# Half 0 of the vision stage mixed first, expert gates on 128 rows, and other orders of loads and stores in a nine-stage kernel

## The edit

In the vision phase the second half's mixed blocks are copied by VectorE and not by ScalarE, and TensorE works in another order: both blocks of half 0, the first block of half 1, the projection of half 0, then the rest. In the joint phase two of the four loads of contexts stand behind the last stores, where it was one. In the experts phase the gates of odd experts go to rows 0 to 63 and those of even experts to rows 64 to 127 (the weights' halves swap with them, and the gates are laid out with even experts ahead of odd ones), so that one GpSimd instruction gates two experts on 128 rows; the gates come in two transfers. The first of five blocks of turned gates is copied and stored alone, the tokens of the first three groups are loaded ahead of it, and the other four blocks are stored after the first loads.

```diff
@@ ExpertWeights.load
-            sp.dma_start(self.w13[:, :, k], dram[w][:, 0:KF].rearrange("e k c -> k e c")).then_inc(landed, 16)
+            for odd in range(2):
+                sp.dma_start(self.w13[:, odd::2, (k + odd) % 2], dram[w][odd::2, 0:KF].rearrange("e k c -> k e c")).then_inc(landed, 16)
...
@@ vit_phase
+        def mixed_copied(f, q, i):
+            S = dve_s if f else act_s
+            pe.wait_ge(S.sem, S.at(f"u{f}{q}", i))
...
-            for q in F2:
-                for f in F2:
-                    mix(f, q, i)
-            for f in F2:
-                attend(f, i)
-            for f in F2:
-                turn_back(f, i)
+            mix(0, 0, i)
+            mix(0, 1, i)
+            mix(1, 0, i)
+            attend(0, i)
+            mix(1, 1, i)
+            turn_back(0, i)
+            attend(1, i)
+            turn_back(1, i)
...
+        def copy_mixed(q, i):
+            dve.wait_ge(pe_s.sem, pe_s.at(f"mixed1{q}", i))
+            for k, p in heads:
+                rows = slice(C * k, C * k + C)
+                u = dve.tensor_scalar(*mixed_rows(1, q, k, p), W.ag[rows, i:i + 1], W.ab[rows, i:i + 1], ALU.mult, ALU.add)
+            u.then_inc(S.mark(f"u1{q}"), 1)
...
             probabilities(1, i)
+            for q in F2:
+                copy_mixed(q, i)
             for f in F2:
                 dve.wait_ge(pe_s.sem, pe_s.at(f"attended{f}", i))
...
@@ joint_phase
-        for k in range(AHEAD - 1):
+        for k in range(AHEAD - 2):
             m.joint_out_weights.load_ctx(sp, m.ctx_landed, k)
         for s in range(NBP):
             store(s, NP - 1, dve_v.at(f"ctx{last_unit[s]}", NP - 1))
-        m.joint_out_weights.load_ctx(sp, m.ctx_landed, AHEAD - 1)
+        for k in range(AHEAD - 2, AHEAD):
+            m.joint_out_weights.load_ctx(sp, m.ctx_landed, k)
...
@@ experts_phase
+    def linear(e):
+        return slice(0, C) if e % 2 else slice(C, 2 * C)
...
         for s in range(R):
-            load(s, 0)
+            load_z(s, 0)
+        sp.wait_ge(act_w.sem, act_w.at("first_gates"))
+        sp.dma_start(by_block[:, 0], gT[:, 0]).then_inc(gates_stored, 16)
+        sp.wait_ge(gates_stored, 16)
+        for s in range(R):
+            load(s, 0, first=True)
+        sp.wait_ge(act_w.sem, act_w.at("gates"))
+        sp.dma_start(by_block[:, 1:GT5], gT[:, 1:GT5]).then_inc(gates_stored, 16)
+        sp.wait_ge(gates_stored, 32)
...
-            pe.matmul(ps[0:k, b, 0:N], w[0:C], z[s][0:C], start=True, stop=True)
-            pe.matmul(ps[0:k, b + 1, 0:N], w[C:2 * C], x, start=True, stop=True).then_inc(pe_u.mark(f"up{n}"), 1)
+            pe.matmul(ps[0:k, b, 0:N], w[plain_rows], z[s][plain_rows], start=True, stop=True)
+            pe.matmul(ps[0:k, b + 1, 0:N], w[gated_rows], x, start=True, stop=True).then_inc(pe_u.mark(f"up{n}"), 1)
...
-                pool.tensor_tensor(gz[s][low, 2 * k:2 * k + 2].rearrange("c e (j p) -> c e j p", j=JG),
-                                   z[s][low].rearrange("c (j p) -> c j p", j=JG).unsqueeze(1).broadcast_to([C, 2, JG, TM]),
-                                   gate_rows[s][low, :, 2 * k:2 * k + 2].rearrange("c j e p -> c e j p"), ALU.mult).then_inc(pool_g.mark(f"g{s}{k}"), 1)
+                pool.tensor_tensor(gz[s][:, k].rearrange("c (j p) -> c j p", j=JG), z[s][:].rearrange("c (j p) -> c j p", j=JG),
+                                   gate_rows[s][:, :, k], ALU.mult).then_inc(pool_g.mark(f"g{s}{k}"), 1)
```

More of the change, by code:

```diff
@@ L346 @@
     KT = HID - KF
-    LOADS = 8
+    LOADS = 10
     def __init__(self, nc, stack, landed, dram):
@@ L679, in vit_phase @@
     X4 = [m.vit_x[:, G * f:G * (f + 1)] for f in F2]
-    fq = [f"{f}{q}" for q in F2 for f in F2]
     both = lambda *names: [f"{n}{f}" for n in names for f in F2]
-    pe_s = Steps(nc, m.whole, "vit_pe", ["h_turned0", "t_proj0", "h_turned1", "scores0", "t_proj1", "scores1"] + [f"mixed{x}" for x in fq] + both("wide", "attended")
+    pe_s = Steps(nc, m.whole, "vit_pe", ["h_turned0", "t_proj0", "h_turned1", "scores0", "t_proj1", "scores1"]
+                 + ["mixed00", "mixed01", "mixed10", "wide0", "mixed11", "attended0", "wide1", "attended1"]
                  + ["f_turned0", "mlp10", "f_turned1", "mlp20", "mlp11", "mlp21"])
-    act_s = Steps(nc, m.whole, "vit_act", ["ha0", "hb0", "t0", "ha1", "hb1"] + both("exp") + [f"u{x}" for x in fq] + both("wide")
+    act_s = Steps(nc, m.whole, "vit_act", ["ha0", "hb0", "t0", "ha1", "hb1"] + both("exp") + ["u00", "u01"] + both("wide")
                   + ["std_f0", "hf0", "std_f1", "gelu0", "hf1", "gelu1"])
@@ L689, in vit_phase @@
     soft = lambda f: [f"{n}{f}" for n in ("rsum", "rrecip", "probs", "probs_t")]
-    dve_s = Steps(nc, m.whole, "vit_dve", both("x_bo") + ["max0", "minus0", "t1"] + soft(0) + ["max1", "minus1"] + soft(1)
+    dve_s = Steps(nc, m.whole, "vit_dve", both("x_bo") + ["max0", "minus0", "t1"] + soft(0) + ["max1", "minus1"] + soft(1) + ["u10", "u11"]
                   + [n for f in F2 for n in [f"x_attn{f}"] + ln(f) + [f"x_b2_{f}"]] + both("x_mlp"))
@@ L693, in vit_phase, with mixed_rows @@
     dve_f = Steps(nc, m.whole, "vit_dve_ends", ["eps", "gain0", "shift0", "gain1", "shift1"])
+    heads = [(k, p) for k in F2 for p in F2]
+    def mixed_rows(f, q, k, p):
+        rows, h = slice(C * k, C * k + C), 2 * p + k
+        return (mixed[f][rows, p, 4 * q:4 * q + 4, :, 0:NTOK].rearrange("c g j r -> c j g r"),
+                ps[rows, 4 * f:4 * f + 4, 0:4 * H * NTOK].rearrange("c j (g h r) -> c j g h r", g=4, h=H)[:, :, :, h])
     def sync(sp):
@@ L731, in scores @@
             mm.then_inc(pe_s.mark(f"scores{f}"), 1)
+        def mixed_copied(f, q, i):
+            S = dve_s if f else act_s
+            pe.wait_ge(S.sem, S.at(f"u{f}{q}", i))
         def mix(f, q, i):
             if q:
-                pe.wait_ge(act_s.sem, act_s.at(f"u{f}0", i))
+                mixed_copied(f, 0, i)
             else:
@@ L748, in attend @@
         def attend(f, i):
-            pe.wait_ge(act_s.sem, act_s.at(f"u{f}1", i))
+            mixed_copied(f, 1, i)
             for k in F2:
@@ L845, in exponential @@
             act.activation(ex[f][:], sc[f][:], ACT.Exp).then_inc(act_s.mark(f"exp{f}"), 1)
-        def copy_mixed(f, q, i):
+        def copy_mixed(q, i):
             if i == 0:
                 act.wait_ge(pool_c.sem, pool_c.at("rest"))
-            act.wait_ge(pe_s.sem, pe_s.at(f"mixed{f}{q}", i))
-            for k in F2:
+            act.wait_ge(pe_s.sem, pe_s.at(f"mixed0{q}", i))
+            for k, p in heads:
                 rows = slice(C * k, C * k + C)
[L853 to L858, removed]
+                u = act.activation(*mixed_rows(0, q, k, p), ACT.Identity, bias=W.ab[rows, i:i + 1], scale=W.ag[rows, i:i + 1])
+            u.then_inc(act_s.mark(f"u0{q}"), 1)
         def copy_wide(f, i):
@@ L882, in scalar @@
             for q in F2:
-                for f in F2:
-                    copy_mixed(f, q, i)
+                copy_mixed(q, i)
             for f in F2:
@@ L2921, in both_gates @@
             dve.wait_ge(S.sem, S.at(f"picked{q}"))
-            dve.tensor_tensor(m.gates[:, at], one1[:, at], wide(rs, at), ALU.mult).then_inc(S.mark(f"gates{q}"), 1)
+            odd_last = m.gates[:, at].rearrange("p j (two e) -> p j e two", two=2)
+            dve.tensor_tensor(odd_last, one1[:, at].rearrange("p j (e two) -> p j e two", two=2), rs[:, at].unsqueeze(2).unsqueeze(3).broadcast_to(list(odd_last.shape)),
+                              ALU.mult).then_inc(S.mark(f"gates{q}"), 1)
         square_sum(0)
@@ L2977, in experts_phase @@
     z = [sb(f"ex_z{s}", [2 * C, N]) for s in range(R)]
-    gate_rows = [sb(f"ex_gate_rows{s}", [2 * C, JG, NE, TM]) for s in range(R)]
+    gate_rows = [sb(f"ex_gate_rows{s}", [2 * C, JG, NE // 2, TM]) for s in range(R)]
     gate_tail = [sb(f"ex_gate_tail{s}", [NT * KT, NT, JG, TM]) for s in range(R)]
-    gz = [sb(f"ex_gz{s}", [2 * C, NE, N]) for s in range(R)]
+    gz = [sb(f"ex_gz{s}", [2 * C, NE // 2, N]) for s in range(R)]
     silu = [sb(f"ex_silu{k}", [KF, N]) for k in range(3)]
@@ L2991, in experts_phase @@
     zl = [Landed(nc, m.whole, f"ex_z_landed{s}", 2) for s in range(R)]
-    gl = [Landed(nc, m.whole, f"ex_gates_landed{s}", 1) for s in range(R)]
+    gl = [Landed(nc, m.whole, f"ex_gates_landed{s}", 2) for s in range(R)]
     tl = [Landed(nc, m.whole, f"ex_tails_landed{s}", NE) for s in range(R)]
     stored = [Landed(nc, m.whole, f"ex_stored{s}", 2) for s in range(R)]
-    pe_w = S1("ex_pe_w", ["gates", "up0", "up1", "up_tail", "down", "down_tail"])
-    act_w = S1("ex_act_w", ["gates", "up0", "up1", "up_tail", "down", "down_tail"])
+    pe_w = S1("ex_pe_w", ["first_gates", "gates", "up0", "up1", "up_tail", "down", "down_tail"])
+    act_w = S1("ex_act_w", ["first_gates", "gates", "up0", "up1", "up_tail", "down", "down_tail"])
     pe_u = S1("ex_pe_up", [f"up{n}" for n in range(NU)])
@@ L3031, in sync, with load_z, load @@
                 S[s].start(sp)
```

(44 more changed lines are left out.)

## What the kernel has to compute

```python
# vision, four layers, 17 tokens, 4 heads
for i in range(DEPTH):
    h = _ln(x, attn_ln_g[i], attn_ln_b[i])
    q, k, v = jnp.split(h @ Wqkv[i], 3, axis=-1)          # then to heads
    a = softmax(einsum('bhqd,bhkd->bhqk', q, k) * scale)
    o = einsum('bhqk,bhkd->bhqd', a, v)
    x = x + o @ Wo[i] + bo[i]
    h = _ln(x, ff_ln_g[i], ff_ln_b[i])
    x = x + gelu(h @ W1[i] + b1[i]) @ W2[i] + b2[i]
# joint attention, 8 heads
ctx = einsum('bhst,btd->bhsd', attn, v).transpose(0, 2, 1, 3).reshape(b, H * KD, s)
out = einsum('bcp,oc->bop', ctx, Wo)
# experts: 8 of them, 2 chosen for each token, 170 hidden features (128 and a tail of 42)
for e in range(NE):
    hh = silu(flat @ w1[e].T) * (flat @ w3[e].T)
    out = out + weights[:, e:e + 1] * (hh @ w2[e].T)
```

## The kernel as it stood

| what | us |
|---|---|
| time, median of three | 1712.21 |
| profiled execution, its own time | 1712.8 |
| its span | 1711.0 |
| TensorE / VectorE / ScalarE / GpSimd busy in the span | 1519.4 / 1175.3 / 840.6 / 345.2 |
| 120 to 337 us (vision): TensorE / VectorE / ScalarE busy | 176.76 / 120.98 / 103.37 |
| 120 to 337 us: granted TensorE clock | 0.81 of full |
| 1400 to 1706 us (experts): TensorE / VectorE / GpSimd busy | 299.93 / 205.39 / 179.72 |
| 1400 to 1706 us: granted TensorE clock | 1.00 of full |
| experts: TensorE idle for VectorE's tail products (line 3230) | 4.7, 12 times |

### One profiled run, no edit

How to read it: one execution, slowest core, us unless ns; L and a number is a source line. 1 busy time by engine, 2 the same in 40 slices (tenths; PEclk the granted TensorE clock), 3 DMA queues, 4 the chain that set the end, 5 groups by cost and what they waited for, 6 DMA issues and landing times.

```text
span 1711.0 us, 41731 instructions
## 1 busy us (share of the span) xinstructions
PE 1519.4 (89%) x13272; PEld 1053.1 (62%) x13272; DVE 1175.3 (69%) x2465; ACT 840.6 (49%) x1875; POOL 345.2 (20%) x236
## 2 busy tenths in 40 slices
PE   7987788759958899999999975999997769999998
PEld 4654455436534788888888843788886634434443
DVE  6954565564644577777777747699996737666665
ACT  2424544415615577777777622355554434444443
POOL 1020000000010000000000000454544057656651
PEclk9968888768978799999999987799996579999999
DMA  9913000000054422222222582001000185665560
GB/s 180 170 37 113 2 2 1 1 8 0 2 124 99 85 69 61 68 65 65 66 63 68 202 302 71 22 21 24 21 17 19 39 162 120 124 132 115 114 135 9
DMA packets 187539, 128.26 MB, mean 75 GB/s; under 512 B 88248, under 2 KB 173352, under 8 KB 185960
## 3 DMA queue, kind: packets, MB, share of 16 engines
q1 hardware_dynamic: 187464, 127.27, 32.6%
HBM read 93.39 MB, written 33.56 MB: 74 GB/s over the span
## 4 chain that ended last, share of the span: by engine, by line
PE 66%; DVE 21%; issue 6%; ACT 4%; SPq 2%; DMA 2%; DVEq 0%; ACTq 0%; POOL 0%; POOLq 0%
PE banks L3115 10%; PE banks L1962 9%; PE banks L1931 6%; PE banks L3128 6%; PE banks L1943 4%; PE banks L1957 2%; DVE ca_sc L2653 2%; PE banks L393 2%; DVE ca_rows L2664 2%; PE banks L2161 2%; PE banks L1913 2%; DVE ca_mx L2648 2%; DVE ex_hid L3230 2%; PE banks L2784 2%; DVE xsum L573 2%
## 5 line engine op out<-in xcount | busy, mean ns | idle before, releaser
L3187 ACT ACTIVATE ex_silu<-banks 128x464 f32<-128x464 f32 (+2 forms) x220 | 122.5, 557 | 182.2 <-PE banks L3116 175.4
L3253 POOL TENSOR_TENSOR ex_gz<-ex_z,ex_gate_rows 64x928 f32<-64x928 f32 x80 | 180.1, 2279 | 101.7 <-DMA ex_gate_rows<-gates_d 99.5
L2055 DVE TENSOR_REDUCE jo_max<-banks 116x4 f32<-116x580 f32 x160 | 121.8, 761 | 80.2 <-PE banks L1931 80.2
L2714 POOL TENSOR_TENSOR ca_k<-ca_t 128x290 f32<-128x290 f32 x32 | 25.7, 803 | 702.4 <-DVE ca_t L2640 702.4
L1962 PE MATMUL banks<-jo_v,jo_pt 128*116 128x65 f32 x1280 | 165.2, 272 | 0.0
L3115 PE MATMUL banks<-ex_z,ex_wup 64*128 64x464 f32 x320 | 151.4, 574 | 10.8 <-issue 10.8
L1962 PEld LDWEIGHTS banks<-jo_v,jo_pt 128*116 128x116 f32 x1280 | 143.5, 182 | 21.4 <-issue 0.5
L3116 PE MATMUL banks<-ex_gz,ex_wup 64*128 64x464 f32 x320 | 151.4, 574 | 0.0
L3223 DVE TENSOR_TENSOR ex_hid<-banks,ex_silu 128x464 f32<-128x464 f32 x160 | 100.6, 635 | 67.2 <-ACT ex_silu L3187 65.2
L2059 DVE TENSOR_TENSOR jo_sc<-banks,jo_max 116x580 f32<-116x580 f32 x160 | 121.8, 761 | 10.9
L1931 PE MATMUL banks<-jo_x,jo_q 64*116 64x145 f32 x1280 | 123.4, 312 | 1.0 <-ACT jo_q L2002 1.0
(11 more groups left out here) (459 smaller groups left out, 3389.2 us busy)
## 6 DMA issues: line engine op xcount, KB each, us to landing
po_cx<-ctx_d SPq DMA_DIRECT2D x64, 290.0 KB, 5.3
ex_gate_rows<-gates_d SPq DMA_DIRECT2D x20, 928.0 KB, 7.1
ctx_d<-jo_ctx SPq DMA_DIRECT2D x64, 280.0 KB
img<-in_x SPq DMA_DIRECT2D x96, 128.0 KB, 6.3
ex_gate_tail<-gates_d SPq DMA_DIRECT2D x160, 76.1 KB
jo_x<-xt_d SPq DMA_DIRECT2D x128, 36.2 KB, 2.1
ca_z<-zt_d SPq DMA_DIRECT2D x64, 72.5 KB, 2.2
ex_z<-zt_d SPq DMA_DIRECT2D x40, 116.0 KB, 2.6
```

The source lines that it names most:

```text
L2055: dve.tensor_reduce(mx[u][:].rearrange("p (j r) -> p j r", r=2), scored, X, ALU.max).then_inc(dve_sc.mark(f"max{n}"), 1)
L3187: act.activation(silu[n % 3][0:k], ps[0:k, 2 * (n % 3), 0:N], ACT.Silu).then_inc(act_s.mark(f"s{n}"), 1)
L3253: pool.tensor_tensor(gz[s][low, 2 * k:2 * k + 2].rearrange("c e (j p) -> c e j p", j=JG), z[s][low].rearrange("c (j p) -> c j p", j=JG).un ...
```

## A guess before measuring

Each stage has its own limit: ScalarE's copy chain in vision, SyncE's load issue at the joint end, the gate path at the experts' start, then TensorE. 1712 - 14 + 4 - 3.5 - 2 = about 1696.5 us, range 1687 to 1706 us.

## On the chip

Run time went down by 0.89%.

The changed kernel takes 1697.36 us (median of four runs, 1694.19 to 1698.38) where the kernel before takes 1712.01 us beside it: a ratio of 0.9911, 95% interval 0.9893 to 0.9928, or 14.7 us less; the interval lies wholly below 1. The forecast was 1696.5 us, with a range of 1687 to 1706 us. The total agrees with the sum; most of its terms do not agree with theirs.

What follows compares the result with a forecast made beforehand.

Steps and rivals of the forecast that it cites:

- 14 us saved in vision: Vision phase: 3 to 4.5 us saved per layer by the new copies and order, about 14 us over four layers.
- 4 us added at the joint phase's end: Joint stage's end: sixteen loads issued behind the stores, not eight in 4.47 us, add 4 us; nothing comes back.
- 3.5 us saved at the experts' start: Experts' start: early block 0 store, z loads out of the way, halved first product, less 0.6 us for second gate load.
- 2 us in their steady part: Later experts: halved GpSimd time mostly off the path; only TensorE's 4.7 us wait for tail products shrinks, by 2 us.
- the chain drawn for half 0: Vision layer: VectorE copies half 1 while half 0 is projected and turned back without waiting for it; 3 to 4.5 us saved.
- The way to the other side: Experts: swapped odd rows cost matmul overlap, 0.15 us on 160 pairs or 24 us, about 1720 us; chance of slower 0.06.

## Afterwards

### Why the prediction was right in its sum and wrong in most of its terms

The forecast of 1696.5 us came from 14 us saved in vision, 4 us added at the joint phase's end, 3.5 us saved at the experts' start and 2 us in their steady part. The changed kernel took 1697.36 us against 1712.01 us. **The main cause is a term that was forecast at 2 us and measured 9.0 us: the steady part of the experts fell from 323.4 to 314.4 us, because GpSimd's gate instructions became half as long (2.16 us to 1.18 us) and VectorE's products no longer waited for them so long.** The second cause is the new vision order, worth about 7.6 us with the text phase behind it, where 14 us were forecast; 3.8 us were lost at the joint phase's end.

**The steady part of the experts: the mechanism was missed, and the size was wrong.** The forecast said that the halved GpSimd time is mostly off the path, and took only part of the 4.7 us in which TensorE was seen to wait for VectorE's tail products. That TensorE does not wait for GpSimd was right. What it missed is that GpSimd holds up VectorE: before the change the tail product of two SBUF tiles took 637 to 643 ns in the 22 cases in which no gate product was running at its start, and up to 2644 ns (median of all 1380 ns) otherwise; 36 of the 38 that started within a gate product ended 0.50 us after that gate product. After the change the median is 642 ns. With nothing but the gate products of the kernel before cut in two (the same rows and order, and more GpSimd time, 68.23 against 59.04 us in a window of 100 us), the steady part took 314.7 us, which is 8.7 of the 9.0 us. So it is the length of one GpSimd instruction that counts, and neither GpSimd's total nor the 128 rows as such. The Trainium skill, SBUF — State Buffer, section Who interferes with whom, says that a VectorE instruction with two SBUF inputs contends with a GpSimd instruction that reads SBUF, and section SBUF: two separate sides that whichever starts first keeps the shared ports for its whole length; the trace agrees (a product of 0.64 us took 2.22 us when it started 0.42 us into a gate product).

**Why 4.7 us of waits were worth 9 us.** The view of waits credited only part. In the steady part up to about its last 5 us TensorE stood idle for 6.3 us before and 1.5 us after. And what follows a stall is slower: a pair of down products that follows a stall takes 1.16 us and not 0.94 us in the chain of waits. From 1400 to 1680 us 16 such pairs were slow before; in the matching stretch after there is none. Sixteen times 0.22 us is 3.5 us. 4.8 and 3.5 us are 8.3 of the 9.0.

**Vision: the step that failed is the chain drawn for half 0.** The forecast saw ScalarE's twelve copies go and charged the filler, the mix of half 1 and VectorE's copy against them, at 3 to 4.5 us saved in each layer. The trace shows 7.1 us for four layers, and part of that is TensorE's clock: the old order took 231.1, 228.4 and 225.4 us in three traces, the new one 224.0, 225.6 and 222.8 us, so in vision itself the change is worth about 4 us in the mean. With the text phase and joint in behind it the mean gain is 7.6 us (436.1 to 441.0 us with the old order, 430.8 to 431.5 us with the new), and with the old vision phase alone put back the whole kernel took 1703.11 us, 5.8 us more: about half of the forecast. Two costs took much of the rest. The five filler products, 1.91 us and 0.33 us ahead of them, came to lie between half 0's second mix and half 1's first; the forecast named them, but took them too cheaply: moved to where TensorE was idle, they shorten the stretch up to half 0's addition from 13.56 to 11.44 us at nearly the same clock, and by 2.5 us in the sum of four layers. And one cost was not seen: ScalarE's square root for half 0, and the table load of 1.28 us ahead of it, stand behind its copy of half 1's projection, which now comes late; from half 0's addition to its normalised rows it takes 5.7 to 6.1 us and not 4.2. With the root put ahead of that copy it takes 4.19 us, and four layers take 3.4 us less from attention addition to MLP addition. VectorE's copies of half 1 ahead of half 0's addition, which the forecast named too, were moved by no run; in the layer shown the addition came 1.6 us after half 0 had been turned back.

**The joint phase's end: right.** The forecast added 4 us because sixteen loads and not eight are issued by SyncE between the last store and the barrier. The issue took 8.29 us and not 4.47, and the next phase began 3.8 us later; with one load put back ahead of the stores that stretch was 7.6 us and the whole kernel took 1692.87 us, 4.5 us less. Nothing was given back later: from there to the gates it was 378.2 us before and 378.3 us after.

**The experts' start: direction right, size wrong, 3.5 us forecast and 0.7 us measured.** The forecast took the loads of tokens out of the way between store and gate load and forgot that in front of the store they hold the same queue: the first block was copied by 1366.64 us and stored only at 1369.75 us, behind six issues of 3.72 us. So the gate loads were issued 6.35 us after the first transpose, no sooner than before (6.12 us); the 0.7 us are the halved first product, which took TensorE's start from 2.35 to 1.38 us after GpSimd's. With those loads behind the store the start fell from 15.2 to 14.4 us; the gate loads were then issued 1.28 us sooner, but their landing took 0.5 us longer.

**The way to the other side did not happen.** Expert products of odd and even experts that fall on the same row half were feared to lose overlap, 24 us. Four up products in a row take 1.79 to 1.83 us in both traces, in each of 85 such stretches before and 88 after (1400 to 1670 us), so no loss of 0.15 us in a pair is seen.

That the total was met is luck. The spans of the two traces differ by 15.5 us, just as forecast (1711.0 and 1695.5 us), but 6.9 us that were missing in vision and 2.8 us at the experts' start were made up by 7.0 us more than forecast in the experts' steady part and by 2.4 us in the text phase and joint in, whose code did not change. The granted clock there was higher after the change (0.87 before and 0.89 after, from 348.4 to 469.0 us and from 341.5 to 459.4 us). Over eight traces the stretch took 209.9 to 210.7 us behind the old vision order and 204.9 to 208.5 us behind the new one, so it goes with the change; why TensorE gets more clock there is left open.

### What to carry to other kernels

Before an engine is called off the path because nobody waits for it, look at the minimum and the median of the instructions that run beside it on another engine: here a median of 1380 ns over a minimum of 636 ns was worth 9 us, and 8.7 us of it were had by nothing but cutting each GpSimd instruction in two. When the order of work is changed, draw each engine's whole queue anew, fillers, roots and transfer issues too: what used to stand in an idle gap (five fillers, six load issues, a copy ahead of a root and its table load) can come to stand on the chain. A sum that is met proves none of its terms; compare stretch by stretch.

### What the runs showed of the hardware that had not been expected

TensorE's clock in the vision phase differs between executions of the same code. The granted clock of a stretch is a mean of its two levels, 1.2 and 2.4 GHz, as a share of the full one. With the old order the stretch from half 0's attention addition to its MLP addition took 13.59 us at a granted clock of 0.87 in two layers of one trace (the kernel before with its gate products split), and 16.3 us at 0.69 in the two others of the same trace; in the trace of the kernel before it took 16.07 to 16.24 us at 0.68 in all four. With the new order it took 15.1 to 15.5 us, at 0.77 to 0.89, in the changed kernel, and 13.89 us in one layer at the full clock in the kernel with the token loads behind the store: longer than the old one at the high clock, shorter than the old one at the low. The two windows of the second layer, attention addition to MLP addition, before and after:

```profile
209.55:225.75 16.20, 12.49 (x53) 7.79 (x54) 9.79 (x17) 6.04 (x10) 0.00 (x0) 0.68 0.00 1
```

```profile
210.32:225.59 15.27, 11.70 (x60) 6.44 (x62) 9.80 (x17) 6.62 (x10) 0.00 (x0) 0.89 0.00 1
```

From the second transposition of probabilities to the MLP addition the four layers of the changed kernel took 0.4 us more and 0.7, 3.7 and 3.0 us less than those of the kernel before. So what the change in vision is worth in a layer depends on the clock that both happen to get, and one trace of each does not measure it.
